# Scan with Silu written by a hyperbolic tangent, and routing with the last counts taken first

## The diff under test

Silu(x) is x/2 (1 + tanh(x/2)). GpSimd halves the convolution's weights and bias once at the start, so the convolution gives x/2; ScalarE evaluates the tangent, in the steps of b=0 (one group), b=1 (two) and b=2 (one) instead of all four in b=1; VectorE then does (tanh + 1) * x/2 as one operation at the end of the same step. The last Sqrt of the scan stands ahead of the last output copies. The first chunk's decay operands are loaded by one queue instead of two.

In both routings the counts of the last tiles come ahead of the shared expert's first products on TensorE, and VectorE's part of these is put between the two choices' slot sums. Two constant operations leave GpSimd: the spread of place numbers goes to ScalarE, the sum of be2 and bs2 to the end of VectorE's routing.

```diff
+        def gate_self(eng, engine, n, s, m):
+            x = xs[s][:, m, :, :]
+            eng.wait_ge(tanh_ready, (n * CONV_CHUNKS + m + 1) * TANH_STEPS)
+            engine.scalar_tensor_tensor(x, x, 1.0, acc[:, m, :, :], ALU.add, ALU.mult).then_inc(xs_ready, 1)
+        TANH_STEPS = 1
+        SILU_AT = {0: (0,), 1: (1, 2), 2: (3,)}
...
-            def silu(n, s):
-                if known(n, 2, CHUNKS):
+            def tanh_half(n, s, m):
+                if m == 0 and known(n, 2, CHUNKS):
                     act.wait_ge(state_psum, (n - 1) * NB)
-                for m in range(CONV_CHUNKS):
-                    act.wait_ge(conv_tap, (n * CONV_CHUNKS + m + 1) * HIST)
-                    nc.scalar.activation(xs[s][:, m, :, :], acc[:, m, :, :], ACT.Silu).then_inc(xs_ready, 1)
+                act.wait_ge(conv_tap, (n * CONV_CHUNKS + m + 1) * HIST)
+                x = xs[s][:, m, :, :]
+                nc.scalar.activation(x, acc[:, m, :, :], ACT.Tanh).then_inc(tanh_ready, 1)
...
-                if b == 1 and known(n, 0, CHUNKS - 1):
-                    silu(n + 1, 1 - s)
+                for m in SILU_AT.get(b, ()) if known(n, 0, CHUNKS - 1) else ():
+                    tanh_half(n + 1, 1 - s, m)
...
+                for m in SILU_AT.get(b, ()) if known(n, 0, CHUNKS - 1) else ():
+                    gate_self(dve, nc.vector, n + 1, 1 - s, m)
...
+            nc.gpsimd.tensor_scalar(sh.conv_w[:], sh.conv_w[:], 0.5, None, ALU.mult).then_inc(hist_clear, 1)
+            nc.gpsimd.tensor_scalar(sh.conv_b[:], sh.conv_b[:], 0.5, None, ALU.mult).then_inc(hist_clear, 1)
-            for h in range(SSM_HEADS // 2, SSM_HEADS):
-                for q in range(2):
-                    load_t(pool, 0, h, q, seg_first)
...
-            nc.gpsimd.tensor_copy(place_nos[:], spread(place_no_bf[:], PORTION)).then_inc(nos_ready, 1)
-            nc.gpsimd.tensor_tensor(be2, be2, bs2[:].unsqueeze(1).broadcast_to([P, EXPERTS, D]), ALU.add).then_inc(nos_ready, 1)
...
             counts(0, FIRST_CHOSEN)
-            shared(0)
             pe.wait_ge(route, ROUTE_TAKEN)
             counts(FIRST_CHOSEN, TILES).then_inc(counts_psum, 1)
+            shared(0)
             shared(1)
...
-            shared(0)
...
             for k in range(TOP):
...
+                if k == 0:
+                    shared(0)
...
+            dve.wait_ge(route, mark(nc.vector.tensor_tensor(be2, be2, bs2[:].unsqueeze(1).broadcast_to([P, EXPERTS, D]), ALU.add)))
```

More of the change, by code:

```diff
@@ L284, in mamba_scan @@
         first_tap = sem("first_tap")
+        tanh_ready = sem("tanh_ready")
         xs_ready = sem("xs_ready")
@@ L290, in mamba_scan @@
         seg_in = sem("seg_in")
-        seg_first = sem("seg_first")
         front_psum = sem("front_psum")
@@ L371, in mamba_scan @@
         CHUNK_LOADS = LOADS_T + 1
-        FIRST_IN = (LOADS_T // 2 + 1) * 16
+        def gate_self(eng, engine, n, s, m):
[4 more added lines that the diff above has]
+        SILU_AT = {0: (0,), 1: (1, 2), 2: (3,)}
         @block.sync
@@ L385, in _ @@
                     sp.wait_ge(decay_psum, (n - 1) * NB)
-                for h in range(SSM_HEADS if n else SSM_HEADS // 2):
+                for h in range(SSM_HEADS):
                     for q in range(2):
@@ L389, in _ @@
                 load_i(sp, n, seg_in)
-                sp.wait_ge(seg_in, FIRST_IN + n * CHUNK_LOADS * 16)
+                sp.wait_ge(seg_in, (n + 1) * CHUNK_LOADS * 16)
         @block.tensor
@@ L416, in decays @@
                 if b == 0:
-                    pe.wait_ge(seg_in, n * (CHUNK_LOADS * 16) + FIRST_IN)
+                    pe.wait_ge(seg_in, (n + 1) * (CHUNK_LOADS * 16))
                 pe.wait_ge(decay_ready, index(unit))
@@ L477, in _ @@
             pe.wait_ge(cum_exp, 3)
-            pe.wait_ge(seg_first, LOADS_T // 2 * 16)
             decays((0, 0, 0))
@@ L491, in pre_copy @@
                 if odd:
-                    act.wait_ge(hist_clear, 1)
                     nc.scalar.copy(pre[:, m, :, 0:HIST], pX[m % 2][:, :, P - HIST:])
@@ L535, in squares @@
                     nc.scalar.copy(ssq[:, :, ds(n, 1)].rearrange("p b c -> p (b c)"), ssq_s[:]).then_inc(ssq_ready, 1)
+                    if not known(n, 0, CHUNKS - 1):
+                        act.wait_ge(rms_step, 1)
+                        nc.scalar.activation(rms[:], ssq[:].rearrange("p b c -> p (b c)"), ACT.Sqrt).then_inc(rms_step, 1)
             def out_proj(unit):
@@ L547, in step @@
                         stage(at(unit, d))
-                if b == 1 and known(n, 0, CHUNKS - 1):
-                    silu(n + 1, 1 - s)
+                for m in SILU_AT.get(b, ()) if known(n, 0, CHUNKS - 1) else ():
+                    tanh_half(n + 1, 1 - s, m)
             dtx = sh.dtx[:].rearrange("p t h -> p (t h)")
+            act.wait_ge(hist_clear, 3)
             pre_copy((0, 0, 0))
@@ L558, in _ @@
             pre_copy((0, 1, 0))
+            tanh_half(0, 0, 0)
             act.wait_ge(sp_dve, 2)
@@ L564, in _ @@
             nc.scalar.copy(sums, sums_T).then_inc(sums_copied, 1)
-            silu(0, 0)
+            tanh_half(0, 0, 1)
+            tanh_half(0, 0, 2)
             pre_copy((1, 0, 1))
+            tanh_half(0, 0, 3)
             for k, dst in enumerate((sh.exp_cum[:], sh.coef[:, :, 1, :], sh.exp_last[:])):
@@ L574, in _ @@
             steps(act, step)
-            act.wait_ge(rms_step, 1)
-            nc.scalar.activation(rms[:], ssq[:].rearrange("p b c -> p (b c)"), ACT.Sqrt).then_inc(rms_step, 1)
             act.wait_ge(proj_ready, TILES)
@@ L643, in step @@
                         stage(at(unit, d))
+                n, b, s = unit
+                for m in SILU_AT.get(b, ()) if known(n, 0, CHUNKS - 1) else ():
+                    gate_self(dve, nc.vector, n + 1, 1 - s, m)
             def taps(j):
@@ L651, in _ @@
             nc.vector.tensor_tensor(sh.dtx[:], sh.dtx[:], sh.dt_bias[:].unsqueeze(1).broadcast_to(per_head), ALU.add).then_inc(sp_dve, 1)
-            dve.wait_ge(hist_clear, 1)
+            dve.wait_ge(hist_clear, 3)
             taps(0)
@@ L679, in _ @@
             for m in range(2):
+                gate_self(dve, nc.vector, 0, 0, m)
+            for m in range(2):
                 nc.vector.tensor_scalar(Wn[:, m, :], sh.W_outT[:, m, :], sh.norm_w[:, m:m + 1], None,
@@ L682, in _ @@
             taps(4)
+            for m in range(2, CONV_CHUNKS):
+                gate_self(dve, nc.vector, 0, 0, m)
             dve.wait_ge(cum_exp, 3)
@@ L747, in _ @@
             nc.gpsimd.tensor_tensor(parts[:, :, 2, :], rests, parts[:, :, 1, :], ALU.subtract).then_inc(seg_step, 1)
-            pool.wait_ge(seg_signs, 16)
-            pool.wait_ge(parts_out, 16)
-            for h in range(SSM_HEADS // 2, SSM_HEADS):
-                for q in range(2):
-                    load_t(pool, 0, h, q, seg_first)
             pool.wait_ge(seg_step, 7)
@@ L907, in _ @@
             nc.gpsimd.memset(taken[:], 0.0).then_inc(consts, 1)
-            nc.gpsimd.tensor_copy(place_nos[:], spread(place_no_bf[:], PORTION)).then_inc(nos_ready, 1)
-            pool.wait_ge(be2_in, 16)
-            be2 = sh.W1[:, :, BE2:]
-            nc.gpsimd.tensor_tensor(be2, be2, bs2[:].unsqueeze(1).broadcast_to([P, EXPERTS, D]), ALU.add).then_inc(nos_ready, 1)
             for c in range(PORTIONS):
@@ L920, in _ @@
                 pool.wait_ge(h_out[s], STEPS // 2 * 16)
-            pool.wait_ge(nos_ready, 2)
             pool.wait_ge(route, ROUTE_SOURCE)
@@ L1060, in _ @@
                 both(comb_copy, 1)
+            if not AFTER_ATTENTION:
+                nc.scalar.copy(place_nos[:], spread(place_no_bf[:], PORTION)).then_inc(nos_ready, 1)
             for q in range(ROUNDS):
@@ L1066, in _ @@
                     both(comb_copy, q + 2)
+            if AFTER_ATTENTION:
+                nc.scalar.copy(place_nos[:], spread(place_no_bf[:], PORTION)).then_inc(nos_ready, 1)
             def gelu(n):
@@ L1238, in _ @@
             assert mark(nc.vector.tensor_scalar(sh.source[:], sh.row[:], TOKENS - 1, None, ALU.bitwise_and)) == ROUTE_SOURCE
+            dve.wait_ge(be2_in, 16)
+            be2 = sh.W1[:, :, BE2:]
+            dve.wait_ge(route, mark(nc.vector.tensor_tensor(be2, be2, bs2[:].unsqueeze(1).broadcast_to([P, EXPERTS, D]), ALU.add)))
             dve.wait_ge(ys_added, EARLY)
```

## What the kernel has to compute

```python
# layer 1: a Mamba-like scan, 4 sequences, 4 heads of 64, state of 128
xBC = silu(causal_depthwise_conv(xBC, conv_w, conv_b))     # 512 channels, 4 taps
dt  = softplus(dt + dt_bias);  A = -exp(A_log)
h   = h * exp(dt * A) + (dt * x) B^T ;  y = h C            # for each token
y   = (y + D * x) * silu(z)
y   = y * rsqrt(mean(y*y) + eps) * norm_w ;  x = x + y @ W_out.T
# layers 2 and 4: 12 experts, the best 2 of each token, and a shared one
logits = (x @ Wr + br) / 1.5 ; top 2, softmax of the two
x = x + geglu(x @ Ws1 + bs1) @ Ws2 + bs2 + sum_k w_k (geglu(x @ We1[e_k] + be1) @ We2[e_k] + be2)
# layer 3: attention
```

## Baseline

| what | us |
|---|---|
| median of three runs | 1344.8 |
| profiled execution, and its span | 1346.8, 1344.5 |
| busy in the span: PE, DVE, ACT, POOL | 1118.6, 970.9, 857.9, 551.1 |
| scan, 126 to 145 us (19.00): PE, DVE, ACT, POOL busy | 18.23, 16.05, 17.31, 11.29 |
| start of the Silu table load in chunk 3, in the last | 88.17, 184.0 (five chunks: 19.17 each) |
| start of TensorE's decay product (L419), five in a row | 124.51, 128.98, 134.11, 139.37, 143.84 |
| start of VectorE's score product (L607) after the Silu block | 134.16, 138.17, 142.18 |
| end of TensorE's output projection (L454), of ScalarE's copy of it (L540) | 125.88, 126.85 |
| residual, four operations of VectorE (L1106), first and second group of f1r | 2.77, 1.12 |
| last Sqrt of the scan (L576) ends, routing starts | 218.17, 219.46 |

### One profiled run, no edit

How to read it: one execution, slowest core, us unless ns; L and a number is a source line. 1 busy time by engine, 2 the same in 40 slices (tenths; PEclk the granted TensorE clock), 3 DMA queues, 4 the chain that set the end, 5 groups by cost and what they waited for, 6 DMA issues and landing times. The chain is left out here.

```text
span 1344.5 us, 34209 instructions
## 1 busy us (share of the span) xinstructions
PE 1118.6 (83%) x9718; PEld 786.5 (58%) x9719; DVE 970.9 (72%) x2250; ACT 857.9 (64%) x2055; POOL 551.1 (41%) x632
## 2 busy tenths in 40 slices
PE   5699994859999983557998999989998878999991
PEld 4366673649999982322433333333334758999991
DVE  4688965775666656669997998979962684666666
ACT  4788873436666654532886887868886635666660
POOL 0355663056777761121222222212223035777771
PEclk9799996679999996665998999989999687999996
DMA  4000001611111114841121112112100331111116
GB/s 119 21 5 3 2 3 40 236 30 42 51 52 52 49 47 137 261 154 26 28 49 30 27 34 45 27 30 47 30 5 25 127 149 36 50 52 52 49 53 195
DMA packets 83432, 82.92 MB, mean 62 GB/s; under 512 B 17802, under 2 KB 68118, under 8 KB 83322
## 3 DMA queue, kind: packets, MB, share of 16 engines
q1 hardware_dynamic: 68730, 57.90, 15.2%
q0 software_dynamic: 10368, 21.53, 5.6%
q10 hardware_dynamic: 4224, 2.10, 0.5%
HBM read 51.99 MB, written 29.43 MB: 61 GB/s over the span
## 5 line engine op out<-in xcount | busy, mean ns | idle before, releaser
L2196 DVE TENSOR_REDUCE ag_cand<-ag_pM 128x8 f32<-128x1024 f32 (+2 forms) x288 | 339.0, 1220 | 34.4 <-PE ag_pM L2015 21.2
L2152 ACT ACTIVATE ag_Pt<-ag_pS 128x512 f32<-128x512 f32 x576 | 309.4, 601 | 84.0 <-PE ag_pS L2041 77.8
L2041 PE MATMUL ag_pS<-a_q,a_k 51*128 51x512 bf16 (+3 forms) x768 | 188.0, 336 | 13.3 <-issue 12.2
L2015 PE MATMUL ag_pM<-a_k,a_q 48*128 48x128 bf16 (+3 forms) x1152 | 173.5, 291 | 15.8 <-DVE ag_cand L2196 10.4
L2081 PE MATMUL ag_pO<-ag_Pt,a_vg 128*32 128x256 f32 (+2 forms) x2304 | 180.0, 396 | 0.7 <-POOL ag_Pt L1970 0.7
L783 POOL DMA_INDIRECT f_xg<-h_rows,f_source x152 | 147.8, 972 | 62.5 <-issue 42.7
L1970 POOL TENSOR_SCALAR_AFFINE_SELECT ag_Pt<-ag_Pt 128x512 f32<-128x512 f32 (+1 forms) x96 | 75.7, 789 | 231.6 <-ACT ag_Pt L2152 230.4
L2041 PEld LDWEIGHTS ag_pS<-a_q,a_k 51*128 51x128 bf16 x768 | 56.5, 95 | 141.5 <-ACT ag_Pt L2152 112.8
L1473 DVE SCALAR_TENSOR_TENSOR f2e_act_r<-f2e_pA,f2e_w,f2e_gl 128x128 f32<-128x128 f32 x228 | 66.0, 345 | 40.2 <-ACT f2e_gl L1427 38.7
L1473 DVE SCALAR_TENSOR_TENSOR f1e_act_r<-f1e_pA,f1e_w,f1e_gl 128x128 f32<-128x128 f32 x228 | 65.9, 345 | 35.6 <-ACT f1e_gl L1427 34.1
L1339 POOL DMA_INDIRECT results<-f1e_yb,f_row x76 | 75.6, 995 | 32.7 <-issue 21.7
(11 more groups left out here) (360 smaller groups left out, 2480.1 us busy)
## 6 DMA issues: line engine op xcount, KB each, us to landing
f_W<-in_We SPq DMA_DIRECT2D x8, 1152.0 KB, 10.9
qk_parts<-a_part SPq DMA_DIRECT2D x16, 384.0 KB, 3.1
a_q<-qk_parts SPq DMA_DIRECT2D x28, 192.0 KB, 3.9
a_k<-qk_parts SPq DMA_DIRECT2D x28, 192.0 KB, 4.5
f_We<-in_We SPq DMA_DIRECT2D x8, 576.0 KB, 12.1
all_big<-results SPq DMA_DIRECT2D x16, 256.0 KB, 3.1
qk_parts<-a_part SPq DMA_DIRECT2D x16, 256.0 KB, 3.5
f2e_back<-results SPq DMA_DIRECT2D x16, 256.0 KB, 5.4
```

The source lines that it names most:

```text
L2015: t = nc.tensor.matmul(pM[p][:, r, at * P:(at + count) * P], q[s][rows, j, qt * P:(qt + 1) * P], k[s][rows, j, first * P:(first + count) * ...
L2041: return nc.tensor.matmul(out[:, at * P:at * P + n], k[s][lanes, j, kt * P:(kt + 1) * P], q[s][lanes, j, tiles.start * P:tiles.stop * P], ...
L2152: nc.scalar.activation(Pt[u % UNIT_SLOTS][:, r, :], pS[slot][:], ACT.Exp, scale=SCALE).then_inc(s_taken, 1)
L2196: nc.vector.tensor_reduce(out, src, AX, ALU.max).then_inc(m_taken, 1)
```

## Timing with the edit

New time over old: 1.0159, so slower.

The changed kernel takes 1366.6 us (median of four runs, 1361.27 to 1367.38), where the kernel before takes 1344.0 beside it: a ratio of 1.0159 (95% interval 1.013 to 1.0187), slower by 22.6 us. The profiled execution is the shortest of the four, 1361.27 us with a span of 1359.4, and that of the kernel before lay above its median, 1346.8 us with a span of 1344.5; so the two traces differ by 14.9 us only (1359.4 - 1344.5). The three longer executions had a mean granted clock of 0.889 to 0.893, the profiled one 0.895; what they lost beyond it was not traced.

What follows compares the result with a forecast made beforehand. The prediction took TensorE to set the scan's pace. Scan chain +13 us, routing -10.3 and the scan's start and end about -0.7 summed to +2 (13 - 11): 1347.0 us, range 1337 to 1354.

Steps and rivals of the forecast that it cites:

- TensorE sets the pace of the scan: Scan: neighbouring steps start 4.47 us apart with hardly a gap; four make 17.9 us of a chunk's 19.15, Silu block 1.27.
- The table loads go: Silu block of the scan: two table loads of 1.28 us vanish, as the tangent needs no load beside Exp.
- the chain of copies, tangent and product: Before step 3's first transposition: copies 0.97, tangent 0.55, VectorE operation 0.74, handing over 0.1; TensorE stands at least 2.36 us.
- A chunk so loses 1.1 to 2.0 us more than before: Scan: the new wait against 1.27 us lost before, with VectorE's lag; 8 to 14 us over seven chunks, 13 taken.
- The routing gains 10.3 us: Both routings: constant operations off GpSimd give 3.6 and 2.1 us; counts ahead of the shared products give 2.3, twice.
- The strongest way to the other side: Scan: slack in ScalarE and VectorE hides the chain, chunk stays 19.15 us, 1334 us in all; faster overall given 0.31.

## Looking back

### Why the prediction was wrong

The main cause of the slower time is the product that was moved to VectorE, made worse by its place at the end of a chain for which TensorE waits. With the four products of a chunk left out and nothing else moved, the kernel took 1339.7 us instead of 1366.6; with the tangents a step earlier as well, 1320.1; with the tangents a step earlier and the products kept, 1353.5.

- *TensorE sets the pace of the scan at 4.47 us a step, 17.9 a chunk.* Right: without the product and with the tangents earlier, a chunk took 17.89 us.
- *The table loads go.* Right: the trace after has none in the scan. Against the kernel with the old scan and the new routing (1331.1 us), the scan without loads and without product gained 11 us, and with these operations on TensorE more was not to be had, since it was busy throughout.
- *TensorE stands at each chunk's start for the chain of copies, tangent and product, at least 2.36 us and up to 0.9 more by VectorE's lag.* Right in the main: 3.25 us in the chunk shown, ended by the product, and 2.55 to 3.92 in the seven waits of the trace.
- *A chunk so loses 1.1 to 2.0 us more than before, 13 us in all.* This is the step that failed: the sum priced the wait by its length alone and put what follows it at nothing. A chunk lost 4.3 us (23.5 instead of 19.17), and the scan 28.4. The wait itself gave 2.0 of the 4.3 (3.25 less the 1.27 lost before), as forecast; over the seven waits, 23.1 us, that is 14.2. The clock gave 1.6: after the wait the input projection took 1.76 us instead of 1.02, at a granted clock of 0.52; with TensorE kept busy by useless transpositions through the same wait a chunk fell from 23.5 to 21.9 us, the scan from 210.9 to 200.8, and the kernel to 1351.6. About 0.7 is left. A part of it is TensorE's wait for a tap of VectorE, 0.28 us in the chunk shown: VectorE lags outside the chain too, with a product that was costed at 0.74 us like a tap that reads PSUM and averaged 0.84, as it takes turns with GpSimd. The rest of the 0.7 was not assigned.
- *The routing gains 10.3 us.* Right within 2 us: the changed routing with the old scan took 1331.1 us, 12 less than the kernel before. The two traces show 6.4 and 5.8 us, the constant operations' stretch gone (0.17 us for 2.12) and the counts ahead of the shared products.
- *The strongest way to the other side was that slack hides the chain.* There was none: the first transposition is the first thing in its step, and it stands behind a chain that starts at the end of the step before.

One expectation of the experiments fell too. With the last product a step earlier the kernel was to take 1340 us and took 1353.5: VectorE was busy for 20.54 of a chunk's 21.60 us, because two products beside a GpSimd operation took 2.70 us. So of the two explanations that were set against each other, TensorE's wait and VectorE's load, each holds for a part. Leaving the product out took 26.9 us off by the medians; which share of that is wait, clock or load was not separated run by run. Of the changed kernel's time 5 us, between the profiled execution and the median, are unexplained; the longer executions had the lower mean clock, but where they lost it is not on record.

### What to carry to other kernels

A function rewritten to save a table load is paid for with an operation on another engine: add that to the load of the engine, and look at what stands at the end of the chain to the next consumer. Where a loop's first operation on the busiest engine waits for a chain that starts at the end of the step before, give the chain a step more of distance: here that took 13 us off, though leaving out the product at the chain's end took off 27. And price an idle wait of TensorE with the slow stretch that can follow it: seven waits of 23.1 us in all cost the scan another 10.1, as the run with TensorE kept busy shows.

### What the runs showed of the hardware

- VectorE's product on two SBUF operands of 128 x 512 takes 0.67 us at its shortest, and two of them took 2.70 us beside a GpSimd operation on SBUF, which itself took 1.92. With the products left out, the GpSimd operation took 1.46 to 1.49 us all 32 times. The convolution's taps on VectorE, of the same shape but with one operand in PSUM, kept 0.75 us beside it, and it kept 1.47.
- In the routing the sum of two constants, 1.75 us on VectorE with both operands in SBUF, overlapped GpSimd's issue of the first gather, which took 1.81 us instead of 1.09 (1.76 instead of 1.08 in the second routing). That the one delayed the other is argued from the overlap, not shown by a run.
- After idle waits of about 2 us, with the product left out, TensorE's granted clock fell in one chunk and not in others: 1.88 us of waiting was followed by a stretch at 0.55 and a projection of 1.92 us, while 2.11 us, and another wait of 1.88, were followed by stretches at 1.00 and projections of 1.02.
